# Row-tiled projections, stacked experts and row-tiled hidden layers in a conv-attention, linear-attention and mixture-of-experts block

## The chip, the cores and the metric

The kernel runs on one core of a Trainium2 chip. A core has five engines with their own instruction streams: TensorE (PE; its weight loads are shown as PEld), VectorE (DVE), ScalarE (ACT), GpSimd (POOL) and SyncE (SP), which issues the transfers. TensorE writes to PSUM, eight banks of 128 partitions by 512 f32; the others read it from there. The metric is the device time of one launch in microseconds; lower is better.

## The reference

32 images of 56 x 56 tokens with 32 channels go through two window-attention blocks (windows of 7 x 7, four heads of 8; the second one shifted and masked), each with a feed-forward layer of 128 hidden units, then through linear attention with 16 heads over all 3136 tokens of an image, then through a mixture of 8 experts of which each token takes 2. Cut to the lines that the change touches:

```python
def ffn(x, w1, b1, w2, b2):                        # both window blocks
    return gelu(x @ w1 + b1) @ w2 + b2             # 32 -> 128 -> 32 channels

# linear attention, x = layer norm of the tokens, 16 heads of 32
q = elu(x @ wq_w.T + wq_b) + 1.0                   # 32 -> 512 features
k = elu(x @ wk_w.T + wk_b) + 1.0
kv_cos, kv_sin = sum over s of (k * cos, k * sin) times v
o = (q_cos @ kv_cos + q_sin @ kv_sin) / (q_cos @ sum(k_cos) + q_sin @ sum(k_sin) + 1e-05)
x = x + concat(o) @ dense_w.T + dense_b

# experts, x = layer norm of the tokens
p = softmax(x @ router_w + router_b); top_p, top_i = top_k(p, 2); top_p /= sum(top_p)
expert_out = einsum('bnd,edc->bnec', x, expert_w) + expert_b
out = sum over the two of top_p * expert_out[top_i]
```

## The kernel before

An image is held channels-first: 128 partitions are four groups of 32 channels, one for each quarter of the image, with 784 tokens in the free dimension, worked in two halves of 392 columns (`HALF`). A weight that acts on 32 channels is therefore stored four times along a block diagonal, `[128, 128]`, so one matmul over all 128 rows does all four quarters.

The work on one image has two halves. The window half (`window_steps`: two blocks of layer norm, query/key/value, scores, softmax, projection, feed-forward) uses PSUM banks `wbank0` to `wbank3`; the linear half (`linear_steps`: layer norm, keys, state, queries, mixing, gates, experts, store) uses `lbank0` to `lbank3`. The loop body runs the window half of image n and the linear half of image n-1 interleaved. In front of the loop stand the setup and the window half of the first image, behind it the linear half of the last one, both unmerged; so there are 31 loop bodies. The interleaving is a table, `RUNS`: pairs of "so many window steps, then so many linear steps". Each engine walks through the same merged list and issues its own instructions of each step, in order. Between engines stand semaphores; before a matmul fills a bank, `w_claim` or `l_claim` waits until the bank's former content has been read, and a reader waits in `w_filled` or `l_filled`.

The steps that matter here:

- `parts` (DVE, lines 1163 to 1169, two halves): the normalized tokens `lxh` are split into three bf16 parts. Then SP copies the parts in 24 transfers (`place_split`) into `xsa` (four slots of 32 rows for each quarter: high, middle, low, high) and `xsb` (high, middle, and ones for the bias). With the weights split alike (`wsa`, `wsb`), two bf16 matmuls over 128 and 96 rows give a projection at nearly f32 precision for one quarter.
- `key` k (28 of them: 4 quarters x 7 tiles of 112 tokens): two bf16 matmuls of 512 columns into one of three banks (`ROTA`); ACT takes the exponential into `ex` (L963), DVE combines it into `kf` (L1198); at every second key two matmuls (`kf,xs`) add a pair of earlier keys to the state.
- `query` j, u (2 halves x 16 blocks): two bf16 matmuls of 392 columns, exponential (L970), combination into `qf` (L1212), and after every four blocks four column-tiled matmuls for the denominator (`qf,kb`).
- `spread`: bf16 selectors (`headsel`) bring the reciprocal denominators to all rows.
- `expert` j, e (2 x 8): a bf16 selector matmul (`gtb,expsel`) brings expert e's gate to the rows, DVE multiplies the tokens by it (L1246, `xg`), and an f32 matmul over 128 rows with the block-diagonal expert weight adds to `acc`.
- `hidden` t, j (2 blocks x 2 halves): four f32 matmuls, one for each quarter, with a `[128, 128]` weight that is zero outside the quarter's 32 rows, into the four window banks; ACT applies Gelu (L944); `ffn` multiplies back, four column tiles into one bank (`qs,wts`).

TensorE runs an f32 matmul as two passes, so the trace counts two instructions for one `mm` call. All matmul calls have the line of the helper, L573.

## Time and profile before

| | us |
|---|---|
| median of three runs | 7388.07 (7385.11 to 7391.63) |
| the profiled execution, its own time | 7397.83 |
| its span, first to last instruction | 7396.0 |
| busy: TensorE, VectorE, ScalarE | 6886.3, 4752.5, 3706.8 |
| mean granted clock of TensorE | 0.974 of 2.4 GHz |

Busy time counts an instant once, however many instructions of the engine overlap in it. Matmuls are pipelined, so the time from one start to the next says what a matmul costs, not its own duration. "Idle before" is the time an engine stood still ahead of a group, with the engine that ended it. The granted clock is 1.0 at 2.4 GHz and 0.5 at 1.2 GHz.

### The profile page before, as it was taken

The page shows a single profiled execution, that of the slowest core. Times are in us where ns is not written, and L with a number is a line of the kernel's source. Part 1 is how long each engine was busy: PE and PEld are TensorE (multiplying, and loading weights), DVE is VectorE, ACT ScalarE, POOL GpSimd, SP SyncE. Part 2 cuts the span into 40 slices and gives each one's busy share as a digit, 9 for nine tenths or more (in the row PEclk, how much of TensorE's full clock was granted, in tenths as well). Part 3 has the DMA queues.
Part 4 walks back from the last instruction along what each step waited for, and adds up shares of the span by engine and source line. Part 5 has one row for each costly group of instructions (what it writes and reads, how often), then busy time and mean ns, then how long its engine had stood idle before and what let it go on. Part 6 is the DMA issues. An engine that isn't in the chain of part 4 may idle for free.

```text
span 7396.0 us, 147772 instructions
## 1 busy us (share of the span) xinstructions
PE 6886.3 (93%) x53876; PEld 3881.7 (52%) x53876; DVE 4752.5 (64%) x9455; ACT 3706.8 (50%) x6721; POOL 411.4 (6%) x164
## 2 busy tenths in 40 slices
PE   7999999999999999999999999999999999999997
PEld 4555555555555555555555555555555555555552
DVE  4666667666666666666666666666666667666665
ACT  3555445554445544455544455444554445554443
POOL 0000000000000000000000000000000000000000
PEclk9999999999999999999999999999999999999998
DMA  1000000000000000000000000000000000000000
GB/s 46 8 12 13 12 6 8 13 12 13 12 2 13 12 13 12 4 10 12 13 12 7 7 12 12 13 12 1 13 12 13 12 6 8 12 13 12 8 3 11
DMA packets 68394, 82.64 MB, mean 11 GB/s; under 512 B 13504, under 2 KB 66752, under 8 KB 67008
## 3 DMA queue, kind: packets, MB, share of 16 engines
q1 hardware_dynamic: 67520, 71.38, 3.7%
q8 instruction: 501, 8.21, 0.5%
q14 instruction: 373, 3.06, 0.1%
HBM read 19.94 MB, written 12.85 MB: 4 GB/s over the span
## 4 chain that ended last, share of the span: by engine, by line
PE 77%; DVE 12%; issue 6%; ACT 4%; DMA 0%; DVEq 0%; ACTq 0%; SPq 0%
PE lbank L573 42%; PE wbank L573 28%; PE wbank L683 5%; DVE mx L1121 2%; DVE pr L1123 1%; DVE xs L1191 1%; PE wbank L711 1%; DVE xh L1095 1%; ACT rs L914 1%; ACT pts L931 1%; ACT lrs L975 1%; ACT lrs L958 1%; DVE lrs L1180 1%; DVE lrs L1176 0%; ACT lrs L977 0%
## 5 line engine op out<-in xcount | busy, mean ns | idle before, releaser
L573 PE MATMUL wbank<-kbd,qs 128*49 128x196 f32 x8192 | 919.2, 335 | 56.2 <-DVE pr L1123 47.5
L931 ACT ACTIVATE pts<-wbank 98x452 f32<-98x452 f32 x1024 | 556.1, 543 | 692.8 <-PE wbank L683 691.2
L1222 DVE TENSOR_TENSOR qf<-qf,lbank 128x392 f32<-128x392 f32 x1024 | 533.9, 557 | 422.0 <-PE lbank L573 421.1
L1198 DVE SCALAR_TENSOR_TENSOR kf<-ex,lbank 112x512 f32<-112x512 f32 x896 | 577.9, 683 | 324.8 <-ACT ex L963 317.8
L928 ACT ACTIVATE pr<-pr 113x392 f32<-113x392 f32 x1024 | 541.1, 528 | 452.9 <-DVE pr L1123 416.9
L573 PEld LDWEIGHTS wbank<-kbd,qs 128*49 128x49 f32 x8192 | 528.9, 124 | 432.9 <-issue 282.6
L963 ACT ACTIVATE ex<-lbank,cst 112x512 f32<-112x512 f32 x896 | 569.7, 683 | 328.3 <-PE lbank L573 328.3
L1012 POOL TENSOR_TENSOR kbd<-ks,cst 128x1568 f32<-128x1568 f32 x128 | 358.7, 2823 | 6704.0 <-DVE ks L1104 6704.0
L573 PEld LDWEIGHTS wbank<-vbd,pts 98*64 98x64 f32 (+1 forms) x16384 | 578.0, 135 | 199.5 <-issue 188.7
L1121 DVE TENSOR_REDUCE mx<-wbank 113x8 f32<-113x392 f32 x1024 | 575.2, 562 | 166.8 <-PE wbank L573 126.1
L970 ACT ACTIVATE ex<-lbank,cst 128x392 f32<-128x392 f32 x1024 | 544.6, 585 | 269.9 <-PE lbank L573 267.0
L573 PE MATMUL wbank<-vbd,pts 98*64 98x18 f32 (+1 forms) x16384 | 676.7, 210 | 0.3
L1212 DVE SCALAR_TENSOR_TENSOR qf<-ex,lbank 128x392 f32<-128x392 f32 x1024 | 530.3, 559 | 166.7 <-ACT ex L970 164.1
L683 PE MATMUL wbank<-cst,pr 113*98 113x113 f32 x4096 | 606.4, 271 | 30.8 <-ACT pts L931 16.0
L573 PE MATMUL wbank<-xh,wts 128*128 128x392 f32 x1536 | 562.6, 502 | 61.9 <-DVE xh L1095 60.2
L1123 DVE TENSOR_TENSOR pr<-wbank,mx 113x392 f32<-113x392 f32 x1024 | 579.8, 566 | 35.1
L683 PEld LDWEIGHTS wbank<-cst,pr 113*98 113x98 f32 x4096 | 390.9, 128 | 310.8 <-issue 249.4
L573 PE MATMUL lbank<-lxparts,headsel 128*128 128x392 bf16 x2048 | 441.6, 333 | 49.6 <-DVE lxparts L1182 48.3
L573 PE MATMUL lbank<-kf,xs 112*64 112x512 f32 x1792 | 486.2, 618 | 0.7 <-DVE kf L1198 0.7
L1246 DVE TENSOR_TENSOR xg<-lxh,lbank 128x392 f32<-128x392 f32 x512 | 276.1, 558 | 288.4 <-PE lbank L573 288.4
L573 PE MATMUL lbank<-xg,wts 128*128 128x392 f32 x1024 | 458.5, 537 | 0.3 <-DVE xg L1246 0.3
L573 PEld LDWEIGHTS wbank<-xh,wts 128*128 128x128 f32 x1536 | 277.0, 189 | 297.7 <-DVE xh L1095 107.6
(157 smaller groups left out, 9863.0 us busy)
## 6 DMA issues: line engine op xcount, KB each, us to landing
xsa<-lxparts SPq DMA_DIRECT2D x512, 49.0 KB, 1.9
xin<-x_dram SPq DMA_DIRECT2D x32, 392.0 KB, 4.7
xsb<-lxparts SPq DMA_DIRECT2D x256, 49.0 KB, 1.9
out_dram<-yo SPq DMA_DIRECT2D x32, 392.0 KB, 3.2
qf<-weights_dram SPq DMA_DIRECT2D x1, 1600.0 KB, 11.8
qf<-consts_dram SPq DMA_DIRECT2D x1, 1536.0 KB, 17.9
cst<-consts_dram SPq DMA_DIRECT2D x1, 1434.0 KB, 14.7
wts<-weights_dram SPq DMA_DIRECT2D x1, 1130.0 KB, 7.5
```

Source lines behind the costliest of these rows:

```text
L573: return nc.tensor.matmul(dst, lhsT, rhs, start=start, stop=stop)
L683: last = nc.tensor.transpose(bank[0:2 * WTOK, k * 128:k * 128 + PAIRQ], pr[:, (u - 2) % 3, k * 2 * WTOK:(k + 1) * 2 * WTOK], ident[0:PAIRQ ...
L928: nc.scalar.activation(pr[:, (u - 1) % 3, :], pr[:, (u - 1) % 3, :], ACT.Exp).then_inc(p_ready, 1)
L931: nc.scalar.activation(pts[:, u % 2, :, :], bank[0:2 * WTOK, :].rearrange("p (k q) -> p k q", k=4)[:, :, 0:PAIRQ], ACT.Copy)\
L963: nc.scalar.activation(ex[0:TILE, s[1] % 3, :], bank[0:TILE, :], ACT.Exp, bias=C("minus1", TILE)).then_inc(e_ready, 1)
L970: nc.scalar.activation(ex[:, u % 3, 0:HALF], bank[:, 0:HALF], ACT.Exp, bias=C("minus1")).then_inc(e_ready, 1)
L1012: nc.gpsimd.tensor_tensor(kbd[:, j, :, :, :], ks[:, j, :].rearrange("p (w q) -> p w q", q=WTOK).unsqueeze(2).broadcast_to(wide), C("headma ...
L1121: V.tensor_reduce(mx[:, u % 2, :], sc, AX_X, ALU.max).then_inc(mx_ready, 1)
L1123: V.tensor_tensor(pr[:, u % 3, :].rearrange("p (a k) -> p a k", k=WTOK), sc, mx[:, u % 2, :].unsqueeze(2).broadcast_to([PAIRQ, 2 * HEADS, ...
L1198: V.scalar_tensor_tensor(out=kf[:, k % 4, :], in0=ex[0:TILE, k % 3, :], scalar=1.0, in1=lbank[lplace[("zk", k)][0]][0:TILE, :], op0=ALU.mi ...
L1212: V.scalar_tensor_tensor(out=qf[:, u, :], in0=ex[:, u % 3, 0:HALF], scalar=1.0, in1=lbank[lplace[("zq", j, u)][0]][:, 0:HALF], op0=ALU.min ...
L1222: V.tensor_tensor(qf[:, u, :], qf[:, u, :], bank[:, 0:HALF], ALU.mult).then_inc(qn_ready, 1)
```

## The change

Four parts of the linear and the window half, and a new `RUNS` table.

- Keys and queries: the split (`parts`, the 24 transfers, `xsa`, `xsb`, `wsa`, `wsb`) is gone. A projection of one quarter is an f32 matmul over that quarter's 32 rows of `lxh` and of the weight `wl`. Three of them, for three quarters or tiles, are issued one behind another at every third step into the three banks, all claimed first. The bias comes in through channel 31: the centred tokens sum to zero, so the weights can be changed to leave channel 31 out (`folded`, a setup matmul), and a new ScalarE step `ones` (two halves) sets that channel's rows to one; row 31 of each group of `wl` is the bias, placed by four transfers. `kf` has six slots instead of four.
- Experts: SP copies each quarter's tokens four times along the partitions (`xrep`, 16 transfers after the second normalization). `expsel` is reordered so that one selector matmul brings the gates of four experts for one quarter; DVE multiplies; one f32 matmul with four experts' weights stacked in the 128 rows (`wexp`) gives that quarter's 32 output rows, four quarters as column tiles. So 16 full matmuls become four groups of four; the selectors and the products stay 16. `xrep` and `xg` lie in `qf`.
- Hidden layer: each of the four matmuls uses only its quarter's 32 rows of weight and tokens.

```diff
 steps
-    steps += [("parts", j) for j in range(2)] + [("turn",)]
+    steps += [("ones", j) for j in range(2)] + [("turn",)]
-        steps += [("expert", j, e) for e in range(EXPERTS + 2)]
+        steps += [("expert", j, v) for v in range(STACKS + 2)]
 RUNS = (
-        (1, 4), (1, 1), (2, 2), (2, 1), (2, 1), (3, 3), (1, 1), (1, 2), (1, 2), (2, 2), (1, 2), (2, 2), (1, 1), (1, 1),
+        (1, 2), (1, 1), (2, 1), (2, 2), (1, 2), (2, 1), (1, 3), (2, 2), (1, 1), (1, 3), (1, 2), (1, 1), (1, 3), (1, 3),
...
 SP
-            def place_split(n):
-                sp.wait_ge(split_ready, nth(n, 2, 1))
-                for g in range(GROUPS):
-                    for to, slot, part in SPLIT_SLOTS:
-                        dst = xsa if to == "a" else xsb
-                        sp.dma_start(dst[32 * slot:32 * slot + 32, g, :], lxparts[32 * g:32 * g + 32, part, :]).then_inc(split_placed[g], 16)
+            def copy_tokens(n):
+                sp.wait_ge(lxh_ready, nth(n, 4, 3))
+                for g in range(GROUPS):
+                    for e in range(STACKED):
+                        sp.dma_start(xrep[CH * e:CH * e + CH, g, :], lxh[CH * g:CH * g + CH, :]).then_inc(xrep_placed[g], 16)
 TensorE, hidden
-                        mm(bank[:, 0:HALF], W(f"w1{t}")[:, g * HID:(g + 1) * HID], xh[:, j, 0:HALF]).then_inc(w_fill(("h", t, j, g)), 1)
+                        rows = slice(32 * g, 32 * g + 32)
+                        mm(bank[:, 0:HALF], W(f"w1{t}")[rows, g * HID:(g + 1) * HID], xh[rows, j, 0:HALF]).then_inc(w_fill(("h", t, j, g)), 1)
 TensorE, key
-                        mm(bank[0:TILE, :], xsa[:, g, c * TILE:(c + 1) * TILE], wsa[:, 0, :], stop=False)
-                        mm(bank[0:TILE, :], xsb[:, g, c * TILE:(c + 1) * TILE], wsb[:, 0, :], start=False).then_inc(l_fill(("zk", k)), 1)
+                    if k < KEYS and k % 3 == 0:
+                        tiles = range(k, min(k + 3, KEYS))
+                        banks = [l_claim(pe, n, ("zk", m)) for m in tiles]
+                        for m, bank in zip(tiles, banks):
+                            c, rows = m // GROUPS, slice(32 * (m % GROUPS), 32 * (m % GROUPS) + 32)
+                            mm(bank[0:TILE, :], lxh[rows, c * TILE:(c + 1) * TILE], wl[rows, 0, :]).then_inc(l_fill(("zk", m)), 1)
 TensorE, query: alike, three blocks at u % 3 == 0
+                            mm(bank[:, 0:HALF], wl[rows, 1, c * 128:(c + 1) * 128], lxh[rows, j * HALF:(j + 1) * HALF])\
+                                .then_inc(l_fill(("zq", j, m)), 1)
 TensorE, expert
-                        last = mm(bank[:, 0:HALF], W("experts")[:, e * 128:(e + 1) * 128], xg[:, (j * EXPERTS + e) % 3, :],
-                                  start=False, stop=e == EXPERTS - 1)
+                        for g in range(GROUPS):
+                            last = mm(bank[32 * g:32 * g + 32, 0:HALF], wexp[:, half, :], xg[:, GROUPS * half + g, :],
+                                      start=False, stop=half == 1)
 ScalarE
+                elif kind == "ones":
+                    act.wait_ge(lxh_ready, nth(n, 4, j))
+                    nc.scalar.activation(lxh[:, tokens], lxh[:, tokens], ACT.Identity, bias=last31[:, :], scale=others[:, :])\
+                        .then_inc(ones_ready, 1)
```

What the change and the new table make of TensorE's order shows at two places. The first is the key stage of a loop body, the keys behind window step `scores 5` (`kbd,qs`: scores; `cst,pr`: transposes; `lxh`, `wl`: tokens and weight of a triple; `kf,xs`: the state pair). Before:

```order
L573 MATMUL lbank<-wsa,xsa 112x512
L573 MATMUL lbank<-wsb,xsb 112x512
L481 REGISTER_ALU
L573 MATMUL lbank<-wsa,xsa 112x512
L573 MATMUL lbank<-wsb,xsb 112x512
L782 REGISTER_ALU
L573 MATMUL lbank<-kf,xs 64x512 x2
L463 REGISTER_ALU
L573 MATMUL wbank<-kbd,qs 49x196 x4
```

After, three keys at once, and two state pairs in one run:

```order
L483 REGISTER_ALU x3
L578 MATMUL lbank<-wl,lxh 112x512 x3
L578 MATMUL lbank<-kf,xs 64x512 x2
L791 REGISTER_ALU
L578 MATMUL lbank<-kf,xs 64x512 x2
L465 REGISTER_ALU
L578 MATMUL wbank<-kbd,qs 49x196 x4
```

Two keys before a pair have become a triple before two pairs, of which the second reads the first key of that triple; a wait for three banks stands ahead of it.

The second place is the last feed-forward layer of the body, second half, on TensorE (`xh,wts`: hidden layer; `qs,wts`: back to 32 channels; `xg,wts`: expert matmul; `cst,lxh`: the transposes of `store`). Before:

```order
L573 MATMUL wbank<-xh,wts 128x392 x4
L573 MATMUL lbank<-xg,wts 128x392
L463 REGISTER_ALU
L740 REGISTER_ALU
L573 MATMUL wbank<-qs,wts 32x392
L740 REGISTER_ALU
L573 MATMUL wbank<-qs,wts 32x392 x2
L740 REGISTER_ALU
L573 MATMUL wbank<-qs,wts 32x392
L883 MATMUL lbank<-cst,lxh 112x128 x7
```

After:

```order
L578 MATMUL lbank<-qf,wexp 32x392 x4
L578 MATMUL wbank<-xh,wts 128x392 x4
L483 REGISTER_ALU
L895 MATMUL lbank<-cst,lxh 112x128 x7
L465 REGISTER_ALU
L748 REGISTER_ALU
L578 MATMUL wbank<-qs,wts 32x392
L748 REGISTER_ALU
L578 MATMUL wbank<-qs,wts 32x392 x2
L748 REGISTER_ALU
L578 MATMUL wbank<-qs,wts 32x392
```

Between the hidden layer and the step that reads its Gelu an expert matmul stood, and the store behind both; now the store's transposes stand between them.

## Rows read from the trace of the kernel before

**Rows 1.** The page: busy time and share by engine; the chain of waits by engine.

```profile
PE 6886.3 (93%) x53876; PEld 3881.7 (52%) x53876; DVE 4752.5 (64%) x9455; ACT 3706.8 (50%) x6721; POOL 411.4 (6%) x164
...
PE 77%; DVE 12%; issue 6%; ACT 4%; DMA 0%; DVEq 0%; ACTq 0%; SPq 0%
```

**Rows 2.** One body by stage: stretch, length, busy per engine, PEclk, DMA, GB/s.

```profile
3143.20:3160.50 17.30, 14.29 (x71) 9.27 (x72) 11.64 (x26) 12.09 (x22) 4.46 (x2) 1.00 0.18 48
3160.50:3214.90 54.40, 53.79 (x510) 29.51 (x508) 39.03 (x70) 33.23 (x60) 1.14 (x1) 1.00 0.07 16
...
3334.50:3370.70 36.20, 33.41 (x144) 19.52 (x143) 13.81 (x26) 11.97 (x19) 0.00 (x0) 0.88 0.03 9
sum 227.50, PE 214.23 PEld 120.91 DVE 147.66 ACT 115.61 POOL 12.85; mean PE 26.78 PEld 15.11 DVE 18.46 ACT 14.45 POOL 1.61
```

**Rows 3.** Timeline, TensorE: start, length, instructions; first and last loop body's start.

```profile
189.58 0.89 PE L603 MATMUL wbank<-cst,xt 112*128 112x112 f32 x7
...
7003.20 0.89 PE L603 MATMUL wbank<-cst,xt 112*128 112x112 f32 x7 [2.94 <-issue]
```

**Rows 4.** Timeline, TensorE, keys of the unmerged linear half.

```profile
7249.24 0.42 PE L573 MATMUL lbank<-wsa,xsa 128*112 128x512 bf16 x1
...
7250.25 1.08 PE L573 MATMUL lbank<-kf,xs 112*64 112x512 f32 x4
7251.26 0.42 PE L573 MATMUL lbank<-wsa,xsa 128*112 128x512 bf16 x1
```

**Rows 5.** Timeline, TensorE, queries and the denominator's column tiles.

```profile
2999.50 0.33 PE L573 MATMUL lbank<-xsa,wsa 128*128 128x392 bf16 x1
2999.67 0.33 PE L573 MATMUL lbank<-xsb,wsb 96*128 96x392 bf16 x1
2999.93 0.87 PE L573 MATMUL lbank<-qf,kb 128*32 128x392 f32 x8
3000.73 0.34 PE L573 MATMUL lbank<-xsa,wsa 128*128 128x392 bf16 x1
```

**Rows 6.** Timeline, TensorE, an expert and a hidden layer.

```profile
3356.12 0.82 PE L573 MATMUL lbank<-xg,wts 128*128 128x392 f32 x2
3356.78 2.79 PE L573 MATMUL wbank<-xh,wts 128*128 128x392 f32 x8
3359.41 0.33 PE L573 MATMUL lbank<-gtb,expsel 96*128 96x392 bf16 x1
```

**Rows 7.** Groups: line, engine, operation, shapes, count, busy us, mean ns, idle before; setup.

```profile
L573 PE MATMUL lbank<-qf 32*128 32x32 f32 x32 | 1.9, 399 | 21.1 <-DVEq L1065 21.1
L573 PEld LDWEIGHTS lbank<-qf 32*128 32x128 f32 x32 | 1.8, 323 | 21.2 <-DVEq L1065 21.2
```

**Rows 8.** Groups of ScalarE and VectorE, the whole span.

```profile
L963 ACT ACTIVATE ex<-lbank,cst 112x512 f32<-112x512 f32 x896 | 569.7, 683 | 328.3 <-PE lbank L573 328.3
L970 ACT ACTIVATE ex<-lbank,cst 128x392 f32<-128x392 f32 x1024 | 544.6, 585 | 269.9 <-PE lbank L573 267.0
L944 ACT ACTIVATE qs<-wbank,bias 128x392 f32<-128x392 f32 x512 | 289.8, 587 | 229.6 <-PE wbank L573 208.9
L931 ACT ACTIVATE pts<-wbank 98x452 f32<-98x452 f32 x1024 | 556.1, 543 | 692.8 <-PE wbank L683 691.2
L1198 DVE SCALAR_TENSOR_TENSOR kf<-ex,lbank 112x512 f32<-112x512 f32 x896 | 577.9, 683 | 324.8 <-ACT ex L963 317.8
L1212 DVE SCALAR_TENSOR_TENSOR qf<-ex,lbank 128x392 f32<-128x392 f32 x1024 | 530.3, 559 | 166.7 <-ACT ex L970 164.1
L1123 DVE TENSOR_TENSOR pr<-wbank,mx 113x392 f32<-113x392 f32 x1024 | 579.8, 566 | 35.1
```

**Rows 9.** Timeline, TensorE, first key of the unmerged linear half, idle before it.

```profile
7241.36 0.64 PE L573 MATMUL lbank<-wsa,xsa 128*112 128x512 bf16 x1 [7.96 <-DMA xsb<-lxparts]
```

**Rows 10.** Timeline, VectorE, the setup's splits, first and last.

```profile
22.87 2.67 DVE L1053 MEMSET xsb<- 32x3136 bf16 x1 [0.69 <-issue]
...
40.25 0.68 DVE L1070 CAST wsb<-qf 32x1024 bf16<-32x1024 f32 x1
```

More of the change, by code:

```diff
@@ L83, in weight_columns @@
     c.add("rbias", EXPERTS)
-    c.add("experts", EXPERTS * 128)
     c.add("ebias", 128)
@@ L91, in weight_columns @@
     c.add("lwd", CHUNKS * CH)
-    return c, early, late
+    used = c.n
+    c.add("experts", EXPERTS * 128)
+    return c, early, late, used
 def const_columns():
@@ L447, in build @@
             l_read[("o2", j)] = (xl_updated, 2, j)
-            for e in range(EXPERTS):
-                l_read[("gb", j, e)] = (xg_ready, 2 * EXPERTS, j * EXPERTS + e)
+            for v in range(STACKS):
+                l_read[("gb", j, v)] = (xg_ready, 2 * STACKS, j * STACKS + v)
             l_read[("acc", j)] = (y_ready, 2, j)
@@ L590, in _ @@
                           raw("lwd")[r:r + 32, c * CH:(c + 1) * CH])
+            for i in range(2):
+                last = mm(wbank[2 + i][:, :], folded, w_raw[:, i, :])
             last.then_inc(setup_pe, 1)
             pe.wait_ge(setup_dve, 4)
-            pe.wait_ge(bias_placed, 16 * PARTS)
+            pe.wait_ge(bias_placed, 16 * GROUPS)
             ident = C("ident")
@@ L783, in linear @@
                         for odd in range(2):
[L784 to L785 removed]
+                            last = mm(bank[64 * odd:64 * odd + 64, :], xs[:, k + odd, :, :].rearrange("p i d -> p (i d)"), kf[:, (k + odd) % 6, :],
                                       start=k == 0, stop=k == KEYS - 2)
@@ L797, in linear @@
                     _, j, u = s
-                    if u < BLOCKS:
-                        c, g = u // GROUPS, u % GROUPS
-                        tokens, features = slice(j * HALF, (j + 1) * HALF), slice(c * 128, (c + 1) * 128)
-                        bank = l_claim(pe, n, ("zq", j, u))
-                        mm(bank[:, 0:HALF], wsa[:, 1, features], xsa[:, g, tokens], stop=False)
-                        mm(bank[:, 0:HALF], wsb[:, 1, features], xsb[:, g, tokens], start=False).then_inc(l_fill(("zq", j, u)), 1)
+                    if u < BLOCKS and u % 3 == 0:
+                        blocks = range(u, min(u + 3, BLOCKS))
+                        banks = [l_claim(pe, n, ("zq", j, m)) for m in blocks]
+                        for m, bank in zip(blocks, banks):
+                            c, rows = m // GROUPS, slice(32 * (m % GROUPS), 32 * (m % GROUPS) + 32)
+                            mm(bank[:, 0:HALF], wl[rows, 1, c * 128:(c + 1) * 128], lxh[rows, j * HALF:(j + 1) * HALF])\
+                                .then_inc(l_fill(("zq", j, m)), 1)
                     if u > GROUPS and u % GROUPS == 1:
@@ L1077, in _ @@
             dve.wait_ge(setup_pe, 3)
+            for i in range(2):
+                V.tensor_copy(wl[:, i, :], wbank[2 + i][:, :])
             for r in range(4):
@@ L1242, in linear @@
                         V.tensor_copy(gt[:, tokens], bank[0:GATE_ROWS, 0:c * TILE]).then_inc(gt_ready, 1)
-                elif kind == "expert" and s[2] < EXPERTS:
-                    _, j, e = s
-                    bank = l_filled(dve, n, ("gb", j, e))
-                    V.tensor_tensor(xg[:, (j * EXPERTS + e) % 3, :], lxh[:, j * HALF:(j + 1) * HALF], bank[:, 0:HALF], ALU.mult)\
+                elif kind == "expert" and s[2] < STACKS:
+                    _, j, v = s
+                    bank = l_filled(dve, n, ("gb", j, v))
+                    if j == 0 and v < GROUPS:
+                        dve.wait_ge(xrep_placed[v], 16 * STACKED * (n + 1))
+                    V.tensor_tensor(xg[:, v, :], xrep[:, v % GROUPS, j * HALF:(j + 1) * HALF], bank[:, 0:HALF], ALU.mult)\
                         .then_inc(xg_ready, 1)
```

112 lines of the change are left out of this document (48 added, 64 removed), and 10 rows, old and new, of the table RUNS.

## The prediction

> **What bounds the kernel now.** I read the page first: TensorE is busy 93% of the span, VectorE 64%, ScalarE 50%, and the chain that ended last runs 77% of its length over TensorE [rows 1]. So a microsecond that TensorE no longer works is a microsecond won, as long as its stream still finds its operands ready. Second, the timeline at the start of each loop body: 30 bodies start between 189.58 and 7003.20 us, one every 227.1 us [rows 3]; there are 31 bodies, a setup and a first window half in front, and an unmerged linear half behind. Third, the table by stage of one body of 227.5 us: TensorE is busy 14.3 of the first 17.3 us, 53.8 of 54.4 while keys and scores share the stream, 33.4 of 36.2 in the expert stage, 214.2 in all; so 13.3 us per body are waits [rows 2]. VectorE has 147.7 us of work per body and ScalarE 115.6, so neither can be the bound on average until a body is under 148 us. The expert stage has a mean granted clock of 0.88, so part of it ran at 1.2 instead of 2.4 GHz.
>
> **What one matmul costs.** The busy time of TensorE overlaps itself, so I take start to start from the timeline. Two keys (four bf16 passes of 512 columns) take 1.01 us, the state pair behind them 1.01 [rows 4]. A query block (two bf16 passes of 392) takes 0.34, 0.17 each; four column-tiled f32 matmuls of 392 columns, which run side by side, take 0.80 until the next start, and the pass ahead of them takes 0.26 instead of 0.17: 0.89 with both changes of tile shape [rows 5]. An f32 matmul of 392 columns on the whole array takes 0.66 (two passes of 0.33), the four of a hidden layer 2.63 [rows 6]. An expert selector is one bf16 pass of 392, 0.17.
>
> **The change, part by part, per body.**
> Row tiles first, as three of the four parts rest on them. No f32 row tile of 392 or 512 columns is in this trace. The nearest rows are the 16 setup matmuls with 32 rows each, four to the four row groups and four banks: 32 passes of 399 ns mean in 1.9 us, and their weight loads of 323 ns in 1.8 us [rows 7]; they overlap about sevenfold, where passes one behind another would need 12.8 us. From above the cost is bounded by no overlap, 0.66 per matmul [rows 6], from below by the column-tiled quad [rows 5]; I take the quad's 0.89, because the setup rows show row groups side by side, loads included. For 512 columns I scale its two passes: 2 x 0.33 x 512/392 = 0.86, plus the same 0.2 of shape changes = 1.05.
> The Trainium skill, "TensorE: Matmul & The Clock Gate", section Part 3 (Packing small matmuls), gives 3.07 times the speed for four row tiles of 32 rows and 512 columns; by it the four hidden matmuls would take 2.63 / 3.07 = 0.86, next to my 0.89, and no run here shows it yet.
>
> - Keys: 28 x 0.505 = 14.1 us of bf16 passes go. Nine triples x 1.05 and one single of about 1.0 come: 10.5. Saves 3.6.
> - Queries: 32 x 0.34 = 10.9 go; ten triples x 0.85 and two singles x 0.80 come: 10.1. Saves 0.8.
> - Experts: 16 x 0.66 = 10.6 go. Stacked four in K they are four column-tiled quads of the kind that the trace holds, 4 x 0.89 = 3.6; the 16 selectors stay at 0.17. Saves 7.0, the surest term.
> - Hidden layer: 16 x 0.66 = 10.6 go, four row-tiled quads come: 3.6. Saves 7.0.
> Together 18.4. Experts and half of the hidden matmuls lie in the stage whose clock is 0.88: their (10.6 + 5.3) - (3.6 + 1.8) = 10.5 us at full speed were 10.5 / 0.88 = 11.9 there, 1.4 more.
> - VectorE loses the eight split operations, at most 0.57 each as the nearest operation of that size [rows 8], 4.5 us. ScalarE gains two of at most 0.59 [rows 8]; on its queue the query copies of the next image stand behind them, and TensorE waits for those. SP's queue loses 24 transfers behind the split and gains 16 behind the second normalization, with the store behind them as before. The copies of tokens are needed only after the whole gate stage, which hides them, and I cost them at nothing; uncovered they would cost what the 24 cost in the unmerged half, an 8.0 us wait [rows 9]. The first key no longer waits for transfers. In the first 17.3 us of a body TensorE waits 3.0; I credit 1.0, between 0 and 3.
>
> What comes back as new waits. A triple claims three banks at once, so it starts only when VectorE has read all three, and a single is also there.
> - In the key stage every second triple is followed by a state pair that needs the first key of that same triple: exponential 0.683 and combination 0.683 [rows 8] after the triple's 1.05, 2.4 us, while only a pair of 1.01 lies between: 2.4 - 1.05 - 1.01 = 0.35, with handoffs 0.65, three times (in the other places a window step lies between): 2.0.
> - Queries 12 to 16 stand in one run, and the single 15 needs the bank of 12 back: 0.585 + 0.559 against a quad of 0.80, 0.6 with handoffs, twice: 1.2.
> - Feed-forward: the four hidden matmuls are now out in 0.89, but ScalarE still needs 4 x 0.587 = 2.35 [rows 8], and the output matmul waits for the fourth. In front of two of the output steps stand three spread steps, in front of the last the store's transposes: waits of about 0.7, 0.7 and 1.5: 2.9. One has five expert steps in front, and no wait.
> That is 6.1. Net per body: 18.4 + 1.4 + 1.0 - 6.1 = 14.7, taken as 15, for 31 bodies 465.
>
> Outside the bodies. Setup: VectorE's splits of bias and weights, most of the stretch from 22.87 to 40.93 us [rows 10], go; four small copies, two weight copies out of PSUM and a transfer behind them come: -10. The unmerged linear half: the wait for the split transfers goes, -8 [rows 9], experts -7; but there no window work lies between triples, and a round trip of 1.05 + 4 x 0.683 = 3.8 stands against 3.0 for three keys, 9 x 0.8 = +7, and one of 0.85 + 3 x 0.585 + 0.559 = 3.2 against 3 x 0.585 = 1.8 for three queries if ScalarE paces those now, 11 x 1.4 = +15 at most. I take +4 of the sum of +7, as TensorE's own waits there are part of it already. All in all 7396 - 465 - 10 + 4 = 6925 span, 6927 with the 1.8 us around it. The profiled execution took 7397.83, the median 7388.07, a factor 0.9987: **6918, taken as 6920**.
>
> **Rivals.**
> A. *The new order table hides the new waits.* For it: the present table leaves 13 of 227 us unhidden, so a table can. Then 18.4 + 1.4 + 1.0 = 20.8 x 31 = 645, and 6740.
> B. *Emptying the banks becomes the bound.* A triple's round trip in the key stage with the window unit's ScalarE and VectorE work in its way is 3.8 + 2 x 0.54 + 2 x 0.57 = 6.0 [rows 8] and 0.3 of handoffs, x 9.3 triples = 59 us for a stage that takes 54.4: the keys lose 4.4 instead of winning 1.6 net, the query stages likewise lose about 5, and a body wins 15 - 6 - 5 = 4: 7270. For it: two more banks are claimed at a time, and ScalarE and VectorE keep every operation. Against: VectorE has only 39.0 us of work in those 54.4 us, so most of the window operations fall beside the triple.
> The Trainium skill, "TensorEngine Tiling (Array Packing)", section PSUM Bottleneck, states this rule: tiling speeds TensorE up but not the reading of PSUM, which may then be the bottleneck. By it B is the likelier one; the 39.0 of 54.4 us speak for half a bottleneck at most.
> C. *Row tiles of full width don't run side by side* (one mechanism: passes of 392 or 512 columns to several banks are taken one by one). Then a key costs 0.86 instead of 0.505 and a query 0.66 instead of 0.34: +10 each and 2 of shape changes, the hidden layers win nothing, the experts win 7, and the new waits mostly vanish, as TensorE comes later than its partners: about +15 per body, **slower, 7850**. It turns at about two abreast: triples of 1.9 and 1.5 and quads of 1.5 would lose 4 and 6 and win 4.6, and the time would be that of before within 1%. Against: the setup rows; for: these are 32 columns wide, so a limit on writing is not seen.
> D. *More of the body at 1.2 GHz.* The expert stage, thinned out, waits for a serial chain, and the granted clock there was 0.88 already. If the mean over the span falls from 0.974 (the table of times) to 0.95, that is 2.4%: 7085.
>
> **How the numbers follow.** Forecast 6820 to 7030: 0.52. A, 6710 to 6820: 0.22, and below 6710 0.03. B, with half measures from 7030 up: 0.13, of which 0.07 above 7130. D: 0.04. C: 0.06. The range of 8 in 10 goes from 6710 to 7130; it leaves out C, most of the upper B and the end of A. A measurement here tells 0.2% from no change. Faster by more: 0.93 (all but C and a sliver of B), within: 0.01, slower: 0.06.
>
> **What would show it.** Starts of a hidden layer's four matmuls a few ns apart, and the next start 0.8 us later: row tiles overlap (C would show 0.66 spacing). Three key matmuls in about 1.05 us. Expert quads of 0.80. TensorE waiting on the key combination in front of a state pair for about 0.6 us, and on the Gelu in front of the output matmul: the new waits; hardly any such row means A. Waits on the key combination in front of the triples themselves, some us per body: B. A body of about 212 us; a granted clock in the expert stage under 0.85: D. I am wrong in the main if the hidden layer does not fall to a third.

## The result, and the profile after

The changed kernel takes 7264.1 us (7245.79 to 7272.15), the kernel before 7389.85 beside it: a ratio of 0.9825, 95% interval 0.9804 to 0.9846. It is faster by 1.75%, 126 us, and the interval excludes no change. 6920 was forecast, in a range of 6710 to 7130; the time lies outside it. A body should have become 15 us shorter and became 5.1 shorter.

The page, answering to [rows 1]: TensorE lost 396 us of busy time, but its share of the chain fell too, and VectorE's and ScalarE's rose from 12% and 4%.

```profile
PE 6490.6 (89%) x53880; PEld 3459.8 (48%) x53880; DVE 4613.8 (64%) x9195; ACT 3677.0 (51%) x6785; POOL 411.6 (6%) x164
...
PE 67%; DVE 15%; ACT 9%; issue 8%; ACTq 0%; DVEq 0%; DMA 0%; SPq 0%
```

The timeline of the body starts, answering to [rows 3]: the first is 7.5 us earlier, and 30 bodies take 222.0 us each instead of 227.1.

```profile
182.10 1.50 PE L610 MATMUL wbank<-cst,xt 112*128 112x112 f32 x7
...
6842.23 1.07 PE L610 MATMUL wbank<-cst,xt 112*128 112x112 f32 x7 [2.98 <-issue]
```

The timeline of TensorE in one body, answering to [rows 4 to 6]: three keys take 1.05 us to the next start (3300.26 to 3301.31), three queries 0.87, an expert quad 0.80, a hidden layer 0.87. Row tiles run side by side, at the sizes that were forecast. Behind them stand the new waits, the last row the one on the Gelu ahead of the last output matmul.

```profile
3300.26 1.12 PE L578 MATMUL lbank<-wl,lxh 32*112 32x512 f32 x6 [0.43 <-DVE xs L1189]
3301.31 1.99 PE L578 MATMUL wbank<-wts,xh 128*98 128x128 f32 x16
...
3406.10 0.93 PE L578 MATMUL lbank<-lxh,wl 32*128 32x392 f32 x6
3406.97 1.99 PE L578 MATMUL wbank<-wts,xh 128*98 128x128 f32 x16
3409.26 0.93 PE L578 MATMUL lbank<-lxh,wl 32*128 32x392 f32 x6 [0.30 <-DVE qf L1210]
3411.45 0.87 PE L578 MATMUL lbank<-qf,kb 128*32 128x392 f32 x8 [1.26 <-DVE qf L1210]
...
3491.03 0.87 PE L578 MATMUL lbank<-qf,wexp 128*32 128x392 f32 x8
3491.83 0.93 PE L578 MATMUL lbank<-yt,wts 96*128 96x392 f32 x2
...
3493.89 0.94 PE L578 MATMUL wbank<-xh,wts 32*128 32x392 f32 x8
3494.76 0.51 PE L578 MATMUL lbank<-gtb,expsel 96*128 96x392 bf16 x2
...
3501.18 1.25 PE L578 MATMUL wbank<-qs,wts 128*32 128x392 f32 x8 [0.70 <-ACT qs L956]
```

Where the gain went shows in windows of one body of each kernel (of before the body of [rows 2]), cut at the same points of the program: body start, first mixing matmul, second layer norm, transposes of the gates, end. Columns: stretch, length, busy time of TensorE, its loads, VectorE, ScalarE, GpSimd, granted clock, DMA share, GB/s. Before:

```profile
3143.25:3260.90 117.65, 112.60 (x875) 60.37 (x875) 78.97 (x151) 72.00 (x129) 7.50 (x3) 1.00 0.06 15
3260.90:3308.47 47.57, 46.15 (x416) 25.45 (x414) 34.48 (x71) 20.36 (x39) 5.34 (x3) 1.00 0.01 1
3308.47:3330.53 22.06, 18.68 (x205) 12.77 (x205) 17.62 (x42) 9.77 (x20) 0.00 (x0) 1.00 0.01 1
3330.53:3370.73 40.20, 36.80 (x191) 22.32 (x191) 16.59 (x32) 13.48 (x22) 0.00 (x0) 0.86 0.03 8
```

After:

```profile
3284.01:3402.95 118.94, 110.37 (x875) 56.15 (x875) 74.87 (x143) 71.93 (x131) 7.50 (x3) 0.96 0.03 7
3402.95:3454.74 51.79, 47.16 (x415) 25.17 (x413) 34.86 (x71) 20.26 (x39) 5.35 (x3) 0.97 0.00 1
3454.74:3477.75 23.01, 19.97 (x207) 13.64 (x205) 18.07 (x43) 9.89 (x20) 0.00 (x0) 0.93 0.31 72
3477.75:3505.64 27.89, 23.09 (x192) 12.31 (x191) 15.93 (x31) 12.79 (x22) 0.00 (x0) 0.98 0.04 10
```

Only the last stage, with the experts, is shorter. In the first three the clock was 1.00 and is now 0.93 to 0.97, in the last it rose from 0.86 to 0.98, and in the first two the time that TensorE isn't busy rose from 5.1 and 1.4 us to 8.6 and 4.6. Over all 30 bodies I split the mean length into three: waits (no matmul of TensorE runs), half of the time at granted clock 0.5 (what the low clock costs, an estimate that counts TensorE as busy in all of that time), and the rest, its work at full clock.

| us per body | length | waits | time at 1.2 GHz | work |
|---|---|---|---|---|
| before | 227.1 | 13.1 | 10.4 | 208.9 |
| after | 222.0 | 21.3 | 16.8 | 192.3 |
| change | -5.1 | +8.2 | +6.4, costs 3.2 | -16.6 |

The waits of TensorE by releaser (line, releaser, us in total, times, longest) name the largest new ones: the combinations of queries (L1210) and keys (L1196), for which it waited 6.9 and 0.7 us before. (The others shown are waits of the layer norm, the spread steps, the router and, on the Gelu, the output matmuls.)

```profile
PE lbank L578 <- DVE qf L1210: 123.3, 172, 2.3
...
PE lbank L578 <- DVE kf L1196: 65.1, 131, 2.7
PE lbank L578 <- DVE lrs L1215: 49.9, 64, 0.8
...
PE lbank L578 <- DVE qf L1220: 43.3, 130, 0.8
...
PE lbank L578 <- DVE lxh L1167: 35.9, 32, 2.2
...
PE wbank L578 <- ACT qs L956: 25.4, 34, 1.6
```

The unmerged linear half grew from 168.92 to 196.48 us, as the windows view shows, before and after: it is at 1.2 GHz most of the time now. The first key waits 2.1 us instead of 8.0 [rows 9], but the next triple 2.75, and at that clock a triple takes 2 us.

```profile
7227.08:7396.00 168.92, 116.60 (x515) 43.35 (x515) 89.78 (x174) 45.10 (x80) 0.00 (x0) 0.85 0.05 12
```

```profile
7064.02:7260.50 196.48, 130.28 (x515) 38.39 (x515) 84.83 (x166) 45.58 (x82) 0.00 (x0) 0.68 0.05 13
```

Its first triples in the timeline:

```profile
7073.22 2.05 PE L578 MATMUL lbank<-wl,lxh 32*112 32x512 f32 x6 [2.12 <-DVE xs L1189]
7078.02 2.05 PE L578 MATMUL lbank<-wl,lxh 32*112 32x512 f32 x6 [2.75 <-DVE kf L1196]
```

### The profile page after: what moved, and what is told of

Its sections match the earlier page's. It is cut to its first block, busy times and chain, and to the rows that moved or that the text cites. A ratio compares the mean times of both kernels' runs of the same rounds, so it can differ in the third digit from the quotient of the medians.

```text
span 7260.5 us, 147229 instructions
## 1 busy us (share of the span) xinstructions
PE 6490.6 (89%) x53880; PEld 3459.8 (48%) x53880; DVE 4613.8 (64%) x9195; ACT 3677.0 (51%) x6785; POOL 411.6 (6%) x164
## 4 chain that ended last, share of the span: by engine, by line
PE 67%; DVE 15%; ACT 9%; issue 8%; ACTq 0%; DVEq 0%; DMA 0%; SPq 0%
PE lbank L578 35%; PE wbank L578 26%; PE wbank L690 5%; ACT ex L988 3%; DVE qf L1210 2%; DVE kf L1196 2%; DVE mx L1133 2%; ACT ex L981 1%; ACT pts L943 1%; DVE qf L1220 1%; ACT lrs L970 1%; PE wbank L718 1%; DVE vbd L1123 1%; PE wbank L610 1%; DVE xs L1189 1%
## 5 line engine op out<-in xcount | busy, mean ns | idle before, releaser
L578 PE MATMUL wbank<-kbd,qs 128*49 128x196 f32 x8192 | 937.5, 345 | 45.0 <-DVE pr L1135 45.0
L1196 DVE SCALAR_TENSOR_TENSOR kf<-ex,lbank 112x512 f32<-112x512 f32 x896 | 572.1, 683 | 346.7 <-ACT ex L981 342.5
L1210 DVE SCALAR_TENSOR_TENSOR qf<-ex,lbank 128x392 f32<-128x392 f32 x1024 | 529.3, 561 | 316.0 <-ACT ex L988 314.1
L578 PE MATMUL lbank<-rab,headsel 128*128 128x392 bf16 x2048 | 461.6, 334 | 84.9 <-DVE rab L1180 43.1
L578 PE MATMUL lbank<-lxh,wl 32*128 32x392 f32 x2048 | 382.6, 576 | 83.9 <-DVE qf L1210 79.0
L1107 DVE SCALAR_TENSOR_TENSOR xh<-wbank,wts,rs 128x392 f32<-128x392 f32 x256 | 156.8, 623 | 385.1 <-ACT rs L928 381.8
L578 PE MATMUL lbank<-wl,lxh 32*112 32x512 f32 x1792 | 363.6, 642 | 35.5 <-DVE kf L1196 20.9
L578 PE MATMUL lbank<-qf,ms 128*64 128x392 f32 x2048 | 393.3, 505 | 1.6 <-DVE qf L1220 1.6
## 6 DMA issues: line engine op xcount, KB each, us to landing
qf<-consts_dram SPq DMA_DIRECT2D x1, 1536.0 KB, 16.7
```

Source lines behind the costliest of these rows:

```text
L578: return nc.tensor.matmul(dst, lhsT, rhs, start=start, stop=stop)
L1196: V.scalar_tensor_tensor(out=kf[:, k % 6, :], in0=ex[0:TILE, k % 3, :], scalar=1.0, in1=lbank[lplace[("zk", k)][0]][0:TILE, :], op0=ALU.mi ...
L1210: V.scalar_tensor_tensor(out=qf[:, u, :], in0=ex[:, u % 3, 0:HALF], scalar=1.0, in1=lbank[lplace[("zq", j, u)][0]][:, 0:HALF], op0=ALU.min ...
```

## The experiments

Each run's median, ratio to the kernel before on the same chip with its 95% interval, and the split of its mean body:

| run | us | ratio | waits | at 1.2 GHz | work |
|---|---|---|---|---|---|
| changed code, old table | 7920.6 | 1.0705 to 1.0744 | 30.1 | 42.4 | 192.0 |
| hidden layers alone, old table | 7436.0 | 1.0049 to 1.0087 | 15.8 | 17.2 | 203.9 |
| experts alone, old table | 7285.1 | 0.9823 to 0.9880 | 14.1 | 12.4 | 202.9 |
| hidden and experts, old table | 7250.9 | 0.9791 to 0.9831 | 16.9 | 16.1 | 197.8 |
| keys and queries alone, old table | 8153.1 | 1.1019 to 1.1065 | 27.1 | 40.7 | 203.5 |
| code before, new table | 7680.9 | 1.0371 to 1.0410 | 20.7 | 11.2 | 210.0 |
| changed, hidden undone | 7418.2 | 1.0016 to 1.0069 | 20.8 | 18.0 | 197.8 |
| changed, keys and queries undone | 7376.1 | 0.9970 to 1.0013 | 21.1 | 15.8 | 196.9 |
| old table, all-row fillers | 7790.9 | 1.0493 to 1.0555 | 27.3 | 17.3 | 203.3 |
| old table, 32-row fillers | 7927.8 | 1.0686 to 1.0747 | 26.5 | 33.2 | 200.5 |
| changed, fillers in waits | 7326.5 | 0.9871 to 0.9928 | 18.3 | 19.3 | 196.2 |
| pairs and quads later | 7176.8 | 0.9693 to 0.9737 | 20.2 | 14.0 | 191.9 |
| later, keys half emptied | 7089.0 | 0.9583 to 0.9622 | 18.0 | 14.3 | 191.6 |
| later, claims one by one | 7148.8 | 0.9665 to 0.9708 | 16.7 | 12.9 | 194.8 |
| later, all-row fillers | 7152.8 | 0.9664 to 0.9696 | 20.4 | 7.9 | 194.2 |
| later, 32-row fillers | 7188.3 | 0.9705 to 0.9744 | 20.2 | 10.6 | 194.2 |
| later, one by one, fillers | 7045.9 | 0.9512 to 0.9563 | 14.7 | 6.9 | 196.9 |
| that run, five more fillers | 7136.2 | 0.9639 to 0.9675 | 14.1 | 13.8 | 197.5 |

**Which part, and the table.** My theory was that the code costs its own gain, by waits and clock; the rival, that the new table does. Five runs keep the old table: the whole change, and parts of it.

```diff
 RUNS = (
-        (1, 2), (1, 1), (2, 1), (2, 2), (1, 2), (2, 1), (1, 3), (2, 2), (1, 1), (1, 3), (1, 2), (1, 1), (1, 3), (1, 3),
+        (1, 4), (1, 1), (2, 2), (2, 1), (2, 1), (3, 3), (1, 1), (1, 2), (1, 2), (2, 2), (1, 2), (2, 2), (1, 1), (1, 1),
...
```

> The changed kernel with the order table of the kernel before (all 246 steps stay the same in number). Theory (the code costs the gain: triples that claim three banks at once, consumers right behind the triple they read, and a slower clock where TensorE's stream is thin): the new table hides part of it, so with the old one the time is no better, 7250 to 7450 us. Rival (the new table is at fault): without it the predicted gain comes back, 6900 to 7100 us.

> The kernel before, with row-tiled hidden layers alone, old table. 16 matmuls of 0.66 us become four quads of 0.9: 7.0 us of TensorE work per body go. Theory (waits for Gelu and the clock take part of it back): 3 to 5 us per body remain, 7230 to 7300 us. Rival of the prediction (only 0.7 + 0.7 + 1.5 us of waits at the output matmuls come back): 4.1 us per body, 7260 us, with the granted clock as before. Rival (the clock takes all of it): 7390 us with a mean clock of 0.96 or less.

> The kernel before, with stacked experts alone, old table. Runs so far: hidden layers alone +47 us, hidden layers and experts -138 us. If the parts add up, experts alone give -185 us: 7200 us, 6 us per body where 7.0 us of TensorE work per body goes (prediction: 7.0 net, 7170 us). Rival (it was the pair that gained, since the hidden layers also thin the last stage): 7290 us or more.

> The kernel before, with row-tiled hidden layers and stacked experts, keys and queries as before (bf16, split), old table. Theory (hidden layers and experts win, keys and queries lose what they win): 10 to 12 us per body, 7020 to 7080 us, a better kernel than both. Rival (a thinner TensorE stream anywhere is paid back by the clock): 5 us per body as in the changed kernel, 7230 us, with a mean clock of 0.955 or less.

> The changed kernel without its hidden layers and experts: f32 row-tiled keys and queries alone, old table. TensorE work per body falls by 3.6 + 0.8 us at best. Theory (their new waits and the clock cost more than that): slower than before by 3 to 7 us per body, 7480 to 7600 us. Rival (the prediction: 4.4 us of work and 1.0 at the head against 3.2 of waits): 2 us per body faster, 7330 us.

The rival falls: without the new table the change is 7% slower than before. All five runs are slower than the theory's figure said, and hidden layers with experts lie near the rival's 7230 us, not at 7020 to 7080. Row-tiled keys and queries are the part that needs it; alone with the old table they cost 764 us. Their bodies are 23.8 us longer than before: 14.0 more of waits, 15.2 for 30.3 us more at 1.2 GHz, 5.4 less of work. The hidden layers alone lose 47 us with 5.0 us less work per body: 2.7 more of waits, mostly on the Gelu (67.4 us in all), and 3.4 for the clock. Experts alone gave 106 us, not the 185 that adding up the other runs gave me; so beside the experts the hidden layers gain 34 us (7285 to 7251) where alone they lose 47.

Three runs use the new table: with the code before, and with one part undone. In the second the four hidden matmuls again span all rows; in the third keys and queries are bf16 as before.

> The kernel before with the new table alone. Theory (the new table bunches steps for triples and brings waits to a kernel without them): slower than before, 7450 to 7600 us. Rival (the new table is better for any code, and part of the change's gain is the table's): 7200 to 7350 us.

> The changed kernel with the hidden layers of the kernel before (full width, 2.6 us each instead of 0.9), new table. Theory (the hidden layer's work was a cover for the Gelu and held the clock up; alone with the old table its row tiles cost 47 us): 0 to 2 us per body come back, 7200 to 7270 us. Rival (the prediction: row-tiled hidden layers win 4.1 us per body): 7390 us.

> Keys and queries of the kernel before (bf16, split), row-tiled hidden layers and stacked experts, new table; with the old table the same code took 7251 us. Against the changed kernel (7264 us) it shows what row-tiled keys and queries bring where the table was made for them. Theory (they bring nothing net: 5.5 us of TensorE work per body against as much in waits and clock): 7230 to 7400 us. Rival (they win as predicted, 2.2 us per body or more): 7330 us or more.

I expected the hidden layers to be worth nothing here, and they are worth 154 us (7418 to 7264); keys and queries are worth 112 (7376 to 7264). With the old table keys and queries cost 670 (7251 to 7921), and the hidden layers cost 47 or gained 34, as the experts were there or not. So no part has a worth of its own: it depends on the table and on the other parts. The new table suits the changed code and costs the code before 3.9%, more than expected.

**The clock.** The time at 1.2 GHz by stage, cut as in the windows above and averaged over the 30 bodies (us):

| kernel | first (keys, first queries) | second (other queries) | third (second norm, gates) | last (experts, store) |
|---|---|---|---|---|
| before | 2.5 | 0.0 | 0.0 | 7.9 |
| hidden and experts, old table | 4.8 | 0.0 | 0.0 | 11.2 |
| keys and queries alone, old table | 24.3 | 5.0 | 0.0 | 11.4 |
| changed code, old table | 18.5 | 13.7 | 0.0 | 10.2 |
| code before, new table | 5.8 | 0.0 | 4.7 | 0.7 |
| changed, keys and queries undone | 6.7 | 0.0 | 3.3 | 5.8 |
| changed, hidden undone | 7.6 | 0.6 | 3.3 | 6.5 |
| changed | 7.5 | 1.9 | 3.1 | 4.2 |

Two things move it. The parts do, under one and the same table: with the code before thinned by hidden layers and experts, the last stage goes from 7.9 to 11.2 us (old table) or from 0.7 to 5.8 (new), and with keys and queries the first goes from 2.5 to 24.3. It is not so everywhere, as the last stage of the changed code has less with its hidden layers thin (4.2) than with them full (6.5). The order of the steps does too: the third stage has none with the old table and 3.1 to 4.7 us with the new one, with the code before as well, and the new table alone takes the last stage from 7.9 to 0.7.

TensorE also waits more between the thinner parts. Whether the rows that a matmul spans matter by themselves, two runs with the old table test. Unused matmuls ("fillers") stand between the first and the other claims of each triple; they write to a bank already claimed, which the next real matmul overwrites. They span all 128 rows in the first run and 32 in the second.

```diff
-                        banks = [l_claim(pe, n, ("zk", m)) for m in tiles]
+                        banks = [l_claim(pe, n, ("zk", k))]
+                        for _ in range(2):
+                            mm(banks[0][:, 0:HALF], headsel[:, 0:128], headsel[:, 0:HALF])          # second run: headsel[r:r + 32, ...] for both
+                        banks += [l_claim(pe, n, ("zk", m)) for m in tiles[1:]]
```

> The changed kernel with the old table (7920 us; 42 us of each body at 1.2 GHz, 12.5 us of waits in front of the triples of keys and queries) plus two unused bf16 matmuls over the whole array (128 rows, 392 columns) between the first and the other two claims of each triple: 22 x 2 x 0.17 = 7.5 us of work per body with no use. Theory (half of the loss is the clock, which falls where TensorE's stream gets thin): time at 1.2 GHz falls to some 15 us per body, 13 us come back, 2 to 4 us of the fillers are not hidden: 7550 to 7700 us. Rival (the waits alone are the loss): 7920 to 8100 us.

> As the run before it, but the unused matmuls take 32 of the array's 128 rows (as the row tiles do), same columns, same places, same 0.17 us each. Theory (a row tile keeps TensorE busy in the trace, but does less for the clock than a matmul over the whole array): the time at 1.2 GHz stays near 42 us per body, 7900 to 8050 us. Rival (busy time alone counts for the clock): as with the matmuls over the whole array.

Useless work made the kernel 130 us faster. Work rose by 11.3 us per body, 2.8 of them in former waits, against 25.1 us less at 1.2 GHz, which is 12.5. (I had expected nearly all of it to be hidden.) The same columns in the same places on 32 rows gave no time back: the time at 1.2 GHz fell by 9.2 us per body only, 8.5 us of work came and 3.6 of waits went. The first stage of one body in the windows view, old table, then all rows, then 32 rows:

```profile
3337.91:3469.53 131.62, 117.09 (x875) 57.15 (x876) 75.32 (x143) 72.48 (x131) 7.51 (x3) 0.91 0.02 4
```

```profile
3292.50:3421.57 129.07, 116.11 (x906) 57.09 (x907) 75.34 (x143) 72.46 (x131) 7.51 (x3) 0.97 0.02 6
```

```profile
3105.16:3239.58 134.42, 121.77 (x906) 59.66 (x907) 75.61 (x143) 72.46 (x131) 7.50 (x3) 0.91 0.02 6
```

TensorE is busy 90% and 91% of the stage with either filler, yet the granted clock is 0.97 and 0.91: fillers on 32 rows did less for the clock than fillers on all rows. (The latter also cost 2.8 us per body more work, which this pair doesn't separate from the rows.) The Trainium skill, "TensorE: Matmul & The Clock Gate", section Part 1 (The HAM clock gate), says the gate follows how busy the array has recently been; the first filler agrees, and the second shows that the busy share of the trace is not that measure.

Fillers in the long waits of the changed kernel itself (spread, norms, state, router) cost 62 us:

> The changed kernel (7264 us; 16.8 us of each body at 1.2 GHz) plus unused bf16 matmuls over the whole array, 0.17 us each, in long waits only: in front of the spread steps (8 and 3, waits of 3.6 and 1.3), the second half's norms (3 each, 0.78), the state (4, 0.88) and the router (4, 1.09). Theory: the clock rises in these places, 5 of 16.8 us at 1.2 GHz go, 2.5 us per body come back: 7190 us. Rival (these waits are not what lowers the clock): 7260 to 7290 us.

Waits fell by 3.0 us per body, fillers added 3.9 of work, and the time at 1.2 GHz rose from 16.8 to 19.3. It rose in the first three stages, where the fillers stand (the second from 1.9 to 4.4, the third from 3.1 to 5.7), and fell in the last (4.2 to 0.7), where none do. So filling the longest waits did not hold the clock up. In the changed kernel a fall in the gate stage, the third, looks so (windows ahead of the fall and behind it): scores and transposes with a wait of 1.4 us at full clock, 3.60 of 5.00 us busy, and then half the clock.

```profile
3462.00:3467.00 5.00, 3.60 (x44) 2.38 (x42) 4.54 (x13) 1.15 (x3) 0.00 (x0) 1.00 0.60 141
3467.00:3470.00 3.00, 3.00 (x32) 2.05 (x28) 2.74 (x7) 1.11 (x4) 0.00 (x0) 0.50 0.66 157
```

The copies of the tokens run then (DMA share 0.60 and 0.66), but they don't lower the clock by themselves: with the old table the changed code has them in the same stage at full clock.

```profile
3526.91:3548.97 22.06, 18.68 (x204) 12.77 (x205) 17.62 (x42) 9.77 (x20) 0.00 (x0) 1.00 0.32 75
```

**The waits.** In the next run the state pairs stand two keys later and the first two denominator quads two steps and one step later, so that they no longer read the triple right ahead of them (`kf` gets eight slots):

```diff
-                    if k >= 3 and k % 2 == 1:
-                        k -= 3
+                    for k in ([k - 5] if k >= 5 and k % 2 == 1 else []) + ([KEYS - 2] if k == KEYS + 1 else []):
-                    if u > GROUPS and u % GROUPS == 1:
-                        c = u // GROUPS - 1
+                    if u in QUADS:                     # (7, 10, 13, 17)
+                        c = QUADS.index(u)
```

> The changed kernel (7264 us), with the state pairs two keys later (kf with eight slots) and the denominator quads at query steps 7, 10, 13, 17 instead of 5, 9, 13, 17, so that none stands right behind the triple that it reads. Theory (waits behind their own triple cost 1.4 us per body at the pairs and 1.26 at the quads): both waits go, 2.7 us per body, 7180 us, and less where the clock gains too. Rival (the wait moves to the next triple's banks, since VectorE and ScalarE set the pace there): within 20 us of 7264.

The time is as expected, the reason half so. Waits in front of pairs and quads went, but all in all TensorE waits 80.2 us on keys (65.1 before the edit) and 107.8 on queries (123.3): they moved in front of the triples, as the rival had it. Of the 2.9 us per body, 1.1 are waits, 1.4 are clock, 0.4 work. What sets the waits there, two runs on top of this one told: one that empties only half of each key's bank (the exponential and the combination of the other 256 columns are left out), and one that issues each row tile when its own bank is free (the edit below).

```diff
-                        banks = [l_claim(pe, n, ("zk", m)) for m in tiles]
-                        for m, bank in zip(tiles, banks):
+                        for m in tiles:
+                            bank = l_claim(pe, n, ("zk", m))
```

> The kernel with pairs and quads put later, in which ScalarE's exponential and VectorE's combination of the keys do only the first 256 of 512 columns (the other half of kf stays at one: that part of the computation is left out); 28 x 0.34 us less on each of the two per body. TensorE's work is unchanged. Theory (the 2.7 us of waits in front of the key triples stand for the emptying of three banks): these waits go, and about 2 to 3 us per body with them, 7080 to 7110 us. Rival (they stand for the window's work in the queues of both engines): the waits stay above 1.5 us, 7140 us or more.

> The kernel with pairs and quads put later, in which each matmul of a triple is issued as soon as its own bank is free, instead of all three when the third is. Theory (the claim of three banks at once costs TensorE 5.9 us per body and lets ScalarE start late): 1 to 3 us per body come back, 7080 to 7150 us. Rival (the matmuls then no longer run side by side, and each wait is followed by a row tile of its own): no gain or a loss, 7180 to 7300 us.

The waits of TensorE with pairs and quads later; then with half the emptying; then with single claims:

```profile
PE lbank L579 <- DVE qf L1209: 107.8, 181, 2.3
...
PE lbank L579 <- DVE kf L1195: 80.2, 100, 2.7
```

```profile
PE lbank L579 <- DVE qf L1210: 106.4, 175, 2.3
...
PE lbank L579 <- DVE kf L1196: 3.4, 3, 1.8
```

```profile
PE lbank L579 <- DVE qf L1209: 31.7, 98, 1.3
...
PE lbank L579 <- DVE kf L1195: 11.1, 36, 0.6
```

Halving ScalarE's and VectorE's work per key takes the waits on keys from 80.2 to 3.4 us, and those on queries, whose emptying was left alone, stay. So in front of the key triples of this kernel the emptying of three banks is the bound. The Trainium skill's rule that the prediction named for rival B ("TensorEngine Tiling (Array Packing)", section PSUM Bottleneck) holds there, at 80 us of 7170. Single claims take 145 us of these waits away, of which 37 come back elsewhere (all waits fall by 3.5 us per body, 108 us). They give some 28 us, little more than the scatter (7122 to 7171 us against 7171 to 7195), as the work rises by 2.9 us per body. Triples come apart: in the timeline the third tile of one starts 1.39 us after the other two and then takes 1.04 by itself, where three together take 1.05.

```profile
3035.09 1.11 PE L579 MATMUL lbank<-wl,lxh 32*112 32x512 f32 x4
3036.48 1.11 PE L579 MATMUL lbank<-wl,lxh 32*112 32x512 f32 x2 [0.28 <-DVE kf L1195]
3037.52 1.08 PE L579 MATMUL lbank<-kf,xs 112*64 112x512 f32 x4
```

**Both together.** All four runs have pairs and quads later. Two of them add fillers in front of the router (5, in a wait of 1.1 us) and of one step of scores (7), with all rows and with 32. The third has single claims, and fillers in front of the router (6) and of the last output matmul (4). The fourth is the third with five more at that step of scores. The third's fillers:

```diff
+                    bank = l_claim(pe, n, ("route",))
+                    fill(bank, 6)
                     pe.wait_ge(lxh_ready, nth(n, 4, 3))
-                    bank = l_claim(pe, n, ("route",))
...
                     bank = w_claim(pe, n, ("y", t, j))
+                    fill(bank, 4 if (t, j) == (1, 1) else 0)
```

> The kernel with pairs and quads put later (7177 us; 14.0 us of each body at 1.2 GHz, 8.5 of them around the gate stage, where the router matmuls of 32 columns and two waits of 1.1 and 1.4 us stand) plus unused bf16 matmuls over the whole array in these two waits: 5 in front of the router, 7 in front of scores 4 of the second block, 0.17 us each, 2.0 us in 2.5 us of waits. Theory (the clock falls after stretches with little array work): most of the 8.5 us go, 3 to 4 us per body come back, 7060 to 7090 us. Rival (something else lowers the clock there): 7170 to 7200 us.

> As the run before it, with the unused matmuls on 32 of the array's 128 rows: same places, same columns. Theory (array work counts, not busy time): a small part of the gain, 7130 to 7180 us. Rival (busy time counts): the same gain as with all rows.

> The kernel with pairs and quads put later and claims one at a time (7149 us; 16.7 us of waits and 12.9 us at 1.2 GHz per body), plus unused bf16 matmuls over the whole array: 6 in front of the router (wait of 1.09 us) and 4 in front of the last output matmul (wait of 0.7 us), 1.7 us in 1.8 us of waits. Theory (waits and clock are two separate terms that add): 5 to 6 us less at 1.2 GHz, 2.5 us per body, 7060 to 7090 us. Rival (what the clock gives, later waits take, as TensorE then waits for the gates and the window's chain): 7130 to 7160 us.

> The run before it (7046 us; 6.4 us per body at 1.2 GHz around the gate stage, which start right behind a wait of 1.4 us at scores 4 of the second block), plus five unused bf16 matmuls over the whole array in that wait, 0.85 us. Theory: 4 to 6 us less at 1.2 GHz, 2 to 3 us per body less 0 to 0.5 for work that isn't hidden, 6970 to 7010 us. Rival (the stage is set by the gates on VectorE, and a faster clock there only lengthens the waits): 7040 to 7060 us.

I had the place of the scores filler wrong: that step stands some 40 us ahead of the wait of 1.4 us that I meant, with no wait of its own, as the last run's timeline of TensorE shows.

```profile
3161.13 0.99 PE L579 MATMUL wbank<-headsel 128*128 128x392 bf16 x5
...
3192.71 1.17 PE L579 MATMUL lbank<-headsel 128*128 128x392 bf16 x6
...
3200.26 0.87 PE L579 MATMUL wbank<-kbd,qs 128*49 128x196 f32 x8 [1.41 <-DVE pr L1142]
```

So "later, all-row fillers" gave 24 us instead of some 90 to 115, in part because 1.2 us of its fillers were plain extra work. Its lead of 35 us over 32 rows, at equal work (194.2 us per body both), goes the way of the first pair, but the last two runs forbid leaning on it: 0.85 us of filler per body, some 40 us ahead, doubled the time at 1.2 GHz and cost 90 us, and 5.8 of the 6.9 us more stand in the gate stage, here in the windows of one body each:

```profile
3568.81:3593.64 24.83, 22.52 (x212) 14.71 (x210) 18.55 (x43) 9.91 (x20) 0.00 (x0) 0.86 0.28 66
```

```profile
3625.26:3651.05 25.79, 24.18 (x213) 15.92 (x211) 18.62 (x43) 9.81 (x20) 0.00 (x0) 0.80 0.27 64
```

The run with single claims and two fillers, 7045.9 us, is the best: 4.6% faster than before, where the change gives 1.75%. Against "one by one" alone it has 6.0 us less at 1.2 GHz, 2.0 less of waits and 2.1 more work per body. Here the two terms add up, then; but how much the clock gives depends on more than the wait that is filled.

## Why the prediction was wrong

- **What a tile costs**: right. 1.05, 0.85 and 0.89 us for triples and quads were forecast and 1.05, 0.87, 0.87 and 0.80 found; rival C is out. The work fell by 16.6 us per body instead of 18.4. With the old table hidden layers and experts together save 11.1 of the 14.0 that were forecast for them, and keys and queries 5.4 for 4.4; what takes the 2.9 back at the first two stays open.
- **The clock**: the step that failed most. I credited 1.4 us per body, because work leaves a stage at 0.88, and put the clock of the other stages at nothing. It cost 3.2 instead, a difference of 4.6 x 31 = 143 us: in the first three stages the time at 1.2 GHz rose from 2.5 to 12.5 us per body. In the last stage it did fall, from 7.9 to 4.2, but not for the reason of the credit: hidden layers and experts put more of it into that stage under either table (7.9 to 11.2, 0.7 to 5.8), and it is the new table that takes it out. Rival D, at 0.04, has nearly the mean clock (0.95, and 0.953 was found, from 0.974), but by luck: it put the loss into the expert stage, where the clock rose. I had read the low clock as a mark of that one stage; the runs show that thinner parts and the order of the steps bring it to other stages. What decides where it falls stays open.
- **New waits**: keys 2.0 forecast; (65.1 - 8.4 in the unmerged half) / 31 = 1.8 found, 1.4 of it at the pairs, where all of it was forecast. Queries 1.2 forecast; (123.3 - 16.1) / 31 = 3.5 found. Of these 2.2 stand in front of triples, where the prediction names the claim of three banks but prices it at the single 15 alone, and 1.3 in front of the first quad, which reads the triple right ahead of it (1.26 at 3411.45). Feed-forward 2.9 forecast; 25.4 / 31 = 0.8 found: only the wait behind the store's transposes came, 0.70 (at 3501.18) for 1.5, and not the two behind spread steps. The credit of 1.0 at the head came (2.6 to 1.6 us of waits ahead of the first key). Without a term were, among others, waits of the spread steps for a bank (1.3 us per body), of the router (0.9) and of the layer norm (0.8). In all +8.2 instead of 6.1 - 1.0 = +5.1, 96 us.
- **Rival B** was a part and not the whole: emptying sets the waits in front of the key triples (of the kernel with pairs and quads later), not the length of the stage. That its 7270 us lie 6 us from the measured time is luck. Its sum loses 11 us per body to emptying and keeps the credit for the clock; found were 5.3 us of waits on keys and queries, and a loss of 3.2 by the clock.
- **Outside the bodies**: the setup gave 9.1 us (the first image's window half starts at 36.1 instead of 45.2), forecast 10. The unmerged half was forecast at +4 and took +27.6: its time at 1.2 GHz rose from 49 to 128 us, which costs 39, and no window work filled the waits for three banks.

The sum: 143 (clock in the bodies), 96 (waits), 1.8 x 31 = 56 (work) and 24 (unmerged half) are 319 of the 335 us between the forecast span of 6925 and 7260.5.

## What to carry to other kernels

Row tiles and stacking give nearly the speed on TensorE that their durations promise, but they take array work out of stages that may keep their length; price the granted clock for every stage that gets thinner or gets another order of steps, not only for the one that is low already. A group of tiles that needs several banks at once needs them empty at once: count the readers' round trip, put consumers one group later, and let each tile start on its own bank. A part measured alone, or under another order, can have the other sign, so the order is to be remade with the code before a part is judged.

## What was not expected of the hardware

Unused matmuls over all 128 rows made a kernel 130 us faster, and the same columns on 32 rows made no difference, at a like busy share of TensorE. And 0.85 us of such work per body moved the time by 90 us, mostly through the clock of a stage some 40 us later whose own steps were the same; why the fall lasts longer there stays open.
